# Relu of four experts split into two activations of 256 columns, with the part orders and fillers set anew

### What is the reference?

```python
h = tok(x)                     # (geom @ W.T + b).mean(-1): 64 tokens of 64
h = concatenate([h, txt], axis=1)            # 96 tokens, d = 64
h = h + ssm(layernorm(h))      # 4 linear state space layers, gelu, layernorm
h = h + ffn(layernorm(h))
h = h + attn(layernorm(h))     # 8 heads, keys j < i only
h = h + lstm(layernorm(h))

def ffn(x):                    # E = 16 experts, F = 128, K = 2
    gate_logits = x @ gate_w + gate_b
    topk_vals, topk_idx = top_k(gate_logits, K)
    topk_w = softmax(topk_vals)
    h = relu(einsum('bsh,ehf->bsef', x, w1) + b1)
    expert_out = einsum('bsef,efh->bseh', h, w2) + b2
    sel = take_along_axis(expert_out, topk_idx[:, :, :, None], axis=2)
    y = x + sum(topk_w[..., None] * sel, axis=2)
    return (y - mean(y)) / sqrt(var(y) + EPS) * gamma + beta

def lstm(x):
    def step(h, c, x_t):
        i_t = sigmoid(x_t @ U_i + b_i + h @ V_i)
        g_t = tanh(x_t @ U_c + b_c + h @ V_c)
        o_t = sigmoid(x_t @ U_o + b_o + h @ V_o)
        c_new = h * c + i_t * g_t
        return o_t * tanh(c_new), c_new
```

### Which lines change?

The activation of a group of four experts is split into two of 256 columns (`relu0` to `relu7`, 48 in all in place of 24). Both halves wait until all four products are in the bank, and the next four products wait for both halves. The tables of parts are set anew for all engines, with eight more rounds ahead of the recurrence (T0 128 in place of 120; the later chunks keep their distance to T0). Which parts VectorE runs between scan and product (DVE_MID) is changed too. The numbers of fillers, summed up over FILLS: ahead of T0 188 before and 189 after; in the six stretches of 16 steps 114, 77, 72, 63, 161, 220 before and 104, 75, 68, 71, 162, 214 after, that is 707 and 694 in the steps.

```diff
--- before.py
+++ after.py
@@ -51,50 +51,50 @@
 
 
 SSM_START = (0, 32, 38, 44, 50, 56)
-START = (0, 87, 103, 119, 135, 151)
-T0 = 120
+START = (0, 95, 111, 127, 143, 159)
+T0 = 128
 END = T0 + T
-AT_WEIGHTS = 40
-PE_SSM = dict(s1=9, t3=39, d1=11, t0=8, s3=29, d3=31, d2=21, t1=17, s0=0, d0=2, s2=19, t2=28)
-ACT_SSM = dict(c0=8, g3=31, c3=39, c2=28, g2=21, c1=17, g0=2, g1=10)
-DVE_SSM = dict(n1=21, n3=42, E2=28, b2=34, v2=32, E1=17, v3=42, v0=13, b0=15, n2=31, E3=38, v1=21, b1=22, b3=44, E0=7, n0=11)
-POOL_SSM = dict(w1=27, y3=44, y0=15, y1=25, w2=37, w0=18, y2=35, w3=47)
-PE_AT = dict(pt0=43, sc2=41, up2=23, sc0=40, pt2=44, wo=-3, pt3=44, z0=45, z1=45, db=31, x3=48, up7=30, dn2=31, sc1=40, x2=37, up3=23, gt=26, up0=20,
-             u0=38, u1=38, x1=17, sc3=41, pt1=43, dn0=24, xt1=39, lg=20, xt0=37, dn1=27, up5=26, dn3=31, up6=29, up1=20, up4=25, ao=46)
-ACT_AT = dict(u1=39, pt0=43, xt1=40, xt0=39, u0=38, e0=41, pt1=44, x2=37, relu0=21, z0=45, e3=42, gt=29, relu2=26, relu1=24, e1=41, z1=45, e2=41,
-              relu3=30, x3=48, th=21, x1=18)
-DVE_AT = dict(pn1=43, fn=15, ks=36, m0=40, mix1=28, r0=41, m1=41, ln=47, h3=46, pn0=42, r1=42, gn=35, ls=46, gs=34, h1=6, mix0=27, ga=20, y=31,
-              mix2=31, la=46, fa=7, ga_=34, fs=6, kn=36, ka=36, mix3=32)
-POOL_AT = dict(h2=48, k=48, red1=41, red0=35, gb=33, hb=42, g=46, l=51, f=17)
-PE_FIRST = dict(up0=45, z0=114, up3=49, dn0=51, pt1=109, kl=31, s0=0, pt0=108, t2=30, xt1=93, s1=2, up1=46, x1=43, kp3=0, x2=90, db=79, t3=36, kp6=30,
-                sc3=107, u1=94, kp5=18, up4=55, x3=119, d1=7, pt3=111, pt2=109, t1=8, dn1=57, dn3=81, kp4=12, q3=32, z1=114, up6=65, d0=0, in1=0,
-                s3=30, gt=61, sc1=103, lg=46, s2=13, xt0=91, in3=23, d3=31, d2=17, wo=39, in4=25, sc2=103, in2=15, q0=31, dn2=79, q1=31, q2=31, u0=93,
-                up5=57, sc0=96, up2=47, ao=116, up7=66, t0=1)
-ACT_FIRST = dict(gt=67, z0=114, c3=36, e0=101, x1=42, kl=33, xt1=100, e3=108, g2=18, c0=3, u1=96, relu1=53, e2=107, pt1=113, relu0=46, g1=5, e1=102,
-                 u0=95, in4=32, c1=13, kp4=17, relu2=61, c2=22, pt0=111, kp5=29, x3=119, g0=2, g3=33, z1=116, in2=13, th=49, x2=91, kp3=3, relu3=79,
-                 xt0=92)
-DVE_FIRST = dict(n0=8, ks=95, gn=94, fn=49, fa=48, b0=12, mix2=90, v1=18, kp5=30, b2=30, ga=56, ln=117, y2=27, mix1=86, b1=22, in3=16, r1=106, m1=104,
-                 fix=36, n1=17, v3=39, mix0=76, kp3=13, r0=105, n2=28, y=87, gs=91, pn0=105, h3=111, fs=47, y3=38, n3=38, m0=103, in2=15, kp6=31,
-                 kn=97, E1=16, v2=29, in5=39, y0=6, in1=11, y1=16, in4=22, h1=46, pn1=106, v0=10, la=114, E3=31, ls=112, mix3=90, kp4=22, E2=23,
-                 ga_=91, b3=40, red=90, E0=2, kl=31, ka=96)
-POOL_FIRST = dict(l=121, h2=98, gb=71, w1=17, ce1=13, w0=3, in3=14, f=53, ce2=13, w3=47, k=101, hb=51, heads=35, ho=42, w2=25, g=96, ce0=4)
-DVE_MID = ("pn1", "fn", "ks", "mix1", "m1", "pn0", "gn", "gs", "y", "fa", "ga_", "ka", "mix3")
+AT_WEIGHTS = 42
+PE_SSM = dict(t2=31, d0=5, d3=35, s2=22, s1=12, s0=2, s3=32, t0=10, d2=25, t1=20, t3=42, d1=15)
+ACT_SSM = dict(g2=30, c3=46, c2=35, c0=15, g3=39, c1=26, g1=20, g0=9)
+DVE_SSM = dict(E2=27, E1=18, v2=32, n1=21, v3=42, n3=41, v1=22, b1=24, b0=14, n0=11, b2=33, E0=7, n2=30, b3=44, E3=37, v0=11)
+POOL_SSM = dict(w1=43, y2=49, y1=41, w0=32, y0=30, w2=52, y3=60, w3=62)
+PE_AT = dict(xt0=39, gt=27, up7=30, lg=20, wo=5, x3=48, x2=37, db=31, sc2=41, up0=19, sc0=40, pt2=44, xt1=39, u0=38, z0=45, z1=45, pt0=43, sc3=41,
+             dn2=31, u1=38, pt3=44, up4=26, dn0=25, pt1=43, dn1=27, up2=24, ao=46, up3=24, up1=20, up6=29, sc1=40, up5=26, dn3=31, x1=17)
+ACT_AT = dict(pt0=44, e0=41, x1=18, x3=48, pt1=44, e1=41, relu6=30, xt1=40, u0=38, x2=37, relu4=27, z0=45, relu5=27, th=21, relu0=20, e2=42, e3=42,
+              relu7=30, relu1=23, relu2=24, z1=45, relu3=24, xt0=39, gt=29, u1=38)
+DVE_AT = dict(h3=46, ks=35, kn=36, mix3=32, ln=47, pn1=43, fn=16, fs=8, fa=12, y=31, h1=7, pn0=42, ls=46, mix1=29, r0=42, m0=40, mix0=28, r1=43,
+              ga=20, gn=35, m1=41, ka=35, la=46, mix2=31, gs=34, ga_=34)
+POOL_AT = dict(gb=34, red1=41, red0=39, f=24, k=49, hb=37, h2=47, g=46, l=55)
+PE_FIRST = dict(pt3=121, kp5=14, d3=32, up7=70, u0=98, up3=52, q0=34, d0=1, kp6=23, d2=20, z0=122, dn3=78, dn0=52, s0=0, sc1=110, t2=27, q1=38, kp4=1,
+                d1=13, x1=44, kp3=0, kl=26, up2=50, x3=127, x2=92, in3=32, in4=33, pt1=118, db=78, t1=14, xt1=97, sc0=108, up6=68, dn2=77, s2=16,
+                xt0=95, u1=101, wo=39, in2=27, q2=39, t0=12, up4=58, sc3=114, up1=46, dn1=64, s3=31, pt0=117, s1=12, sc2=112, in1=1, pt2=120, t3=35,
+                up5=58, q3=44, ao=124, z1=122, up0=45, lg=48, gt=56)
+ACT_FIRST = dict(u0=99, u1=100, g0=1, e1=114, x1=48, kp5=12, relu3=62, g3=30, relu2=59, x2=96, c2=15, kp4=6, g2=14, kl=29, relu4=63, c0=6, relu0=48,
+                 relu1=50, e0=105, c1=11, pt1=122, relu7=80, in4=34, in2=23, g1=10, x3=127, xt0=102, kp3=4, gt=62, c3=35, pt0=119, z0=123, xt1=103,
+                 relu5=71, e2=114, th=53, relu6=77, z1=124, e3=114)
+DVE_FIRST = dict(kp4=13, gs=88, red=84, E2=25, y3=34, kl=33, ga=53, kn=94, h1=44, gn=89, v2=29, kp3=1, mix0=74, h3=122, y2=25, E0=0, v0=9, ks=93,
+                 ls=122, ga_=88, E1=15, in2=16, b3=38, ln=126, r0=115, n1=18, in5=41, ka=93, r1=116, in4=31, n2=27, v1=18, mix2=83, y0=1, kp5=23,
+                 n3=35, fs=44, b1=19, b2=32, pn1=116, n0=5, mix1=76, in1=14, fa=45, b0=13, mix3=83, y=83, in3=18, fix=36, y1=16, m1=113, pn0=115,
+                 kp6=26, la=124, E3=32, v3=37, fn=49, m0=112)
+POOL_FIRST = dict(gb=77, ce0=14, heads=50, h2=111, w3=54, k=112, w2=30, ho=35, f=65, ce1=15, w1=22, l=133, ce2=19, hb=96, w0=0, g=108, in3=27)
+DVE_MID = ("mix3", "fs", "y", "mix1", "r0", "mix0", "r1", "ga", "gn", "gs", "ga_")
 FILL_AT = (40, 10, 4, 7, 0, 5, 8, 0)
-FILLS = ((0, 0, 0, 0, 4), (0, 17), (0, 2), (0,), (0,), (0,), (0,), (0, 0), (0, 30), (0,), (0,), (0,), (0, 0), (0, 0), (0,), (0, 0), (0,), (0, 0), (0,
-...
-         (2,), (20, 4, 10), (0, 0, 0), (1, 0), (9, 0, 0), (6, 0, 0), (16,), (21, 0, 0), (2, 0, 0), (1, 0, 0), (4, 0), (1,), (18, 0), (6,), (16,),
-         (16,), (0,), (16,), (16,), (12,), (16,), (18,), (16,), (8,), (14,), (16,), (16,), (18,), (16,))
+FILLS = ((0, 0, 0), (0, 0, 12, 0), (0,), (0,), (0,), (0,), (0,), (0,), (0,), (0,), (0,), (0,), (0, 1, 15), (0, 0), (0, 0, 21), (0,), (0, 3), (0,),
+...
+         0, 0, 0), (0, 0), (12,), (20,), (16,), (5,), (21, 0), (8, 0, 0), (0, 0, 0), (6, 0, 0), (7, 0, 1), (0,), (26, 10, 0), (2, 0, 0), (0, 0, 0),
+         (3, 6), (1,), (18, 0), (5,), (16,), (16,), (0,), (14,), (14,), (12,), (16,), (16,), (16,), (14,), (12,), (15,), (16,), (16,), (16,))
 
 
 def stages(first, ssm, others, g):
@@ -497,10 +497,10 @@
                 act.activation(gs[:, c, 3:4], gs[:, c, 2:3], ACT.Tanh, scale=0.5).then_inc(S("g_th"), 1)
 
             def relu(c, q):
-                act.wait_ge(S("up"), 8 * c + 2 * q + 2)
+                act.wait_ge(S("up"), 8 * c + q // 2 * 2 + 2)
                 if c >= 2 and q == 0:
                     act.wait_ge(S("dn"), 4 * c - 4)
-                act.activation(HR[:, c % 2, 512 * q:512 * q + 512], PS[:, 5, :], ACT.Relu).then_inc(S("hr"), 1)
+                act.activation(HR[:, c % 2, 256 * q:256 * q + 256], PS[:, 5, q % 2 * 256:q % 2 * 256 + 256], ACT.Relu).then_inc(S("hr"), 1)
 
             def gates_out(c):
                 act.wait_ge(S("g_t"), c + 1)
@@ -1105,7 +1105,7 @@
             def up(c, q):
                 if q % 2 == 0:
                     pe.wait_ge(S("x1_f"), c + 1)
-                    take(5, ("hr", 4 * c + q // 2 + 1))
+                    take(5, ("hr", 8 * c + q + 2))
                 for e in range(2 * q, 2 * q + 2):
                     i = mm(PS[:, 5, e % 4 * 128:(e % 4 + 1) * 128], W1[:, e, :], XF1[:, c, :], start=True, stop=True)
                 i.then_inc(S("up"), 1)
@@ -1123,7 +1123,7 @@
             def down(c, q):
                 if q % 2 == 0:
                     take(7, ("tw", 4 * c + q + 2))
-                pe.wait_ge(S("hr"), 4 * c + q + 1)
+                pe.wait_ge(S("hr"), 8 * c + 2 * q + 2)
                 for e in range(4 * q, 4 * q + 4):
                     for r in half:
                         i = mm(PS[r, 7, e % 8 * D:(e % 8 + 1) * D], HR[:, c % 2, e * 128 + r.start:e * 128 + r.stop], W2[:, e, :], start=True, stop=True)
```

### What does the profiler show before the change?

How to read it: one execution, slowest core, us unless ns; L and a number is a source line. 1 busy time by engine, 2 the same in 40 slices (tenths; PEclk the granted TensorE clock), 3 DMA queues, 4 the chain that set the end, 5 groups by cost and what they waited for, 6 DMA issues and landing times.

```text
span 238.0 us, 10777 instructions; the slowest of 8 cores (236.6 to 238.0 us)
## 1 busy us (share of the span) xinstructions
PE 223.4 (94%) x4421; PEld 184.1 (77%) x4421; DVE 137.5 (58%) x651; ACT 124.1 (52%) x505; POOL 77.2 (32%) x199
## 2 busy tenths in 40 slices
PE   8998999999999999999999999998998999889995
PEld 4777878877878778788788877877787787767874
DVE  5446554466854256466756685677648664744443
ACT  2111332234227634787568855885578646765442
POOL 2125544567360355303540254124421260000000
PEclk9999999999999999999999999999999999999999
DMA  5544000000000000000000000000000000000000
GB/s 132 147 120 143 35 6 0 6 6 0 4 3 3 3 0 3 3 4 4 3 8 4 3 3 10 3 6 3 6 3 3 4 10 3 3 3 7 5 3 6
DMA packets 2798, 4.25 MB, mean 18 GB/s; under 512 B 1085, under 2 KB 2365, under 8 KB 2621
## 3 DMA queue, kind: packets, MB, share of 16 engines
q1 hardware_dynamic: 2318, 3.17, 5.1%
q10 hardware_dynamic: 432, 0.39, 0.6%
HBM read 3.37 MB, written 0.20 MB: 15 GB/s over the span
## 4 chain that ended last, share of the span: by engine, by line
PE 67%; DVE 12%; ACT 12%; issue 5%; POOL 4%; ACTq 0%; DVEq 0%; POOLq 0%
PE PS L910 12%; PE PS L1110 9%; PE PS L1211 7%; PE PS L1129 4%; DVE Cc L788 4%; PE PS L1065 3%; PE PS L1045 3%; PE PS L919 3%; PE PS L1188 3%; PE PS L1144 3%; PE PS L963 3%; ACT Tc L564 2%; PE PS L1164 2%; ACT P L533 2%; ACT AB L560 2%
## 5 line engine op out<-in xcount | busy, mean ns | idle before, releaser
L910 PE MATMUL PS<-busy 128*128 128x128 bf16 x895 | 67.1, 220 | 0.0
L910 PEld LDWEIGHTS PS<-busy 128*128 128x128 bf16 x895 | 54.2, 99 | 3.9 <-issue 1.5
L243 POOL TENSOR_TENSOR stats<-stats,mhalf 128x1 f32<-128x1 f32 x43 | 24.0, 558 | 61.3 <-DVE stats L238 61.2
L788 DVE TENSOR_TENSOR_SCAN Cc<-AB 64x24 f32<-64x24 f32 x96 | 20.7, 216 | 34.6 <-ACT AB L560 33.5
L560 ACT ACTIVATE AB<-PS 64x16 f32<-64x16 f32 x96 | 17.8, 186 | 32.8 <-PE PS L1211 32.2
L1211 PE MATMUL PS<-HX,WM 128*32 128x8 f32 x768 | 28.7, 181 | 6.2 <-DVE HX L793 3.5
L1211 PEld LDWEIGHTS PS<-HX,WM 128*32 128x32 f32 x768 | 19.9, 109 | 18.7 <-DVE HX L793 9.8
L1110 PE MATMUL PS<-XF,WU 128*128 128x128 f32 x192 | 31.3, 292 | 0.0
L564 ACT ACTIVATE Tc<-Cc 64x8 f32<-64x8 f32 x96 | 20.5, 214 | 10.3 <-DVE Cc L788 5.0
L1110 PEld LDWEIGHTS PS<-XF,WU 128*128 128x128 f32 x192 | 24.6, 191 | 1.1
L793 DVE SCALAR_TENSOR_TENSOR HX<-TO,Tc 64x8 f32<-64x8 f32 x96 | 15.1, 158 | 15.6 <-ACT Tc L564 15.0
(11 more groups left out here) (184 smaller groups left out, 396.9 us busy)
## 6 DMA issues: line engine op xcount, KB each, us to landing
WM<-moew SPq DMA_DIRECT2D x1, 882.5 KB, 5.5
WU<-upw SPq DMA_DIRECT2D x1, 524.1 KB
WA<-attw SPq DMA_DIRECT2D x1, 518.0 KB, 5.6
XR<-xf SPq DMA_DIRECT2D x1, 384.0 KB, 5.9
WL<-layw SPq DMA_DIRECT2D x1, 256.0 KB, 5.4
WS<-ssmw ACTq DMA_DIRECT2D x1, 192.0 KB, 3.5
out<-O SPq DMA_DIRECT2D x6, 32.0 KB, 1.5
XR<-xf SPq DMA_DIRECT2D x1, 128.0 KB, 4.4
```

The costliest lines, as they stand in the source:

```text
L243: pool.tensor_tensor(st[:, 11:12], st[:, 10:11], mhalf[:, :], ALU.pow).then_inc(S(tag + "_rs"), 1)
L788: dve.tensor_tensor_scan(Cc[:, :, :].rearrange("p b k -> p (b k)"), ab[0], ab[1], 0.0, ALU.mult, ALU.add).then_inc(S("cc"), 1)
L910: mm(PS[:, 3, 384:512], busy[:, :], busy[:, :], start=False, stop=True, skip_group_check=True)
```

### How long did it take before?

| | us |
|---|---|
| device time, median of 3 (lowest, highest) | 242.38 (242.33, 242.39) |
| the profiled execution's device time | 239.77 |
| its span, slowest core (fastest core) | 238.0 (236.6) |
| TensorE busy | 223.4 |
| VectorE busy | 137.5 |
| ScalarE busy | 124.1 |
| GpSimd busy | 77.2 |

### What happened to the run time?

Run time went up by 1.7%.

| | us |
|---|---|
| before, median of 5 (lowest, highest) | 242.33 (239.91, 242.39) |
| after, median of 5 (lowest, highest) | 245.04 (244.81, 245.23) |
| ratio after / before, 95% interval | 1.0167 (1.0096 to 1.0237) |
| profiled execution of after: device time, span of the slowest core (fastest core) | 245.02, 243.2 (237.7) |

Slower, where faster was forecast, and outside the range. In a later comparison the kernel after took 244.86 us (244.68 to 245.25, 6 executions) against 239.85 us for the kernel before, ratio 1.0199 (1.0151 to 1.0247). The median of before in the first comparison is high: three of its five executions took 242.3 to 242.4 us, and wherever that kernel took 241.8 to 242.5 us in the later comparisons, a core of it, too, had a lower clock (mean 0.978 or 0.986, span 240 to 241 us in place of 237 to 238).

A forecast was written before the change was run, and what follows sets the result against it. TensorE was taken to set the pace, its matmuls and fillers on the chain of waits. 242.4 - 0.6 (shorter relu blocks) - 0.5 (fewer fillers) + 0.2 (new waits) gave 241.5 us, range 239.8 to 243.3 us.

The forecast's parts named there:

- The start of the sum: Time of the whole kernel before the change, from which the forecast subtracted its gains: 242.4 us.
- Nothing for the part ahead of the first step: Ahead of the recurrence's first step: same work, fillers 188 and 189, eight further rounds without cost; counted as zero.
- The price of the split: ScalarE relus: two halves take about 770 ns, 173 ns more; 24 groups add about 4.2 us, nearly all in idle time.
- The gain of the split: Three places in the recurrence with the long relu on the chain: a half there saves about 0.2 us each, 0.6 in all.
- The 0.2 us for new waits that the new order brings: Allowance for new waits from the new order of parts: 0.2 us given back, raising 241.3 to 241.5 us.
- The 0.5 us won by 13 fillers fewer, at 62 ns each,: TensorE fillers in the steps, 707 to 694: 0.8 us if all lie on the path, 0.5 us counted.
- The strongest way to the other side: Back-to-back halves block steps 770 ns instead of 597 at half of 24 groups: 2 us, giving 243.9 us; slower had 0.30.

### Why was the prediction wrong?

**The main cause of the outcome** is TensorE's granted clock, for which the prediction had no term. In each of the five executions of the kernel after that were timed, and in the six of a later comparison, at least one core had a mean clock under 0.99, 26 of 40 and 19 of 48 cores in all. In the traces the clock is at half (0.50, 1.2 GHz) for about 10 us, from 125 or from 177 us on. A core with that takes 151.3 us for the 96 steps, one without it 147.2, so it costs 4.1 us, and as the metric is the slowest of 8 cores, one such core is enough. With 20 fillers more in the steps of the key transposes no core has it, in 10 executions, and the time is 241.1 us in place of 245.0.

**What made the clock fall** is the new place of `up2` and `up3`, the matmuls of experts 4 to 7 of the next chunk. They are the only full-array matmuls of real work between a chunk's x2 transpose and its scores; the kernel after has them one step later, and its fillers do not make up for them (13 and 17 in the two runs behind which the clock falls in the trace, 35 and 19 in the other two). Put back, together with the relu half that frees their bank, with the split and all 883 fillers kept, the time is 239.8 us. Put late in the kernel before, which has no split, they bring that kernel to 252.0 us, with falls also in the two chunks whose fillers kept their number. The other 1.2 us, which the steps of undisturbed cores lost (147.2 against 146.0 us), comes back with the first of these moves.

**The start of the sum**, 242.4 us, held such a fall already, as far as the record shows: executions of the kernel before at 241.8 to 242.5 us had a core with a mean clock of 0.978 or 0.986, those without one took 239.9 us. From there 1.2 and 4.1 us lead to 245.2; measured were 245.0.

**Nothing for the part ahead of the first step**, since rounds cost nothing and work and fillers are the same there, was right: the first step starts at 87.5 to 89.0 us in both kernels.

**The price of the split**, put at 173 ns a group and 4.2 us of ScalarE time, nearly all of it hidden, was right in that it is hidden and wrong in size. With the split alone the steps take 145.9 us against 146.0; with the new tables they take 147.2 us with halves and with 512 columns alike. A half takes 383 ns, as forecast, but two in a row take 0.66 us together against 0.60 for the whole, as they overlap, so a group costs 0.06 us more. ScalarE's busy time for the relus grew by 1.4 us with the split alone (14.3 to 15.7 us on one core) and by 2.4 us in the kernel after, where some halves stand apart.

**The gain of the split**, 0.2 us at each of three places where the relu stands on the chain, was wrong: the split alone gave nothing. There the step waits for both halves, which stand on the chain for 0.53 to 0.55 us in place of 0.48. On an undisturbed core of the kernel after (core 7) no relu stands on the chain during the steps any more, and still its steps are 1.2 us longer. A piece on the chain tells what was waited for, not what a shorter piece brings.

**The 0.2 us for new waits that the new order brings** is the term of the sum that was mis-sized: without any fall of the clock the steps lost 1.2 us, and the lost time came back when three parts were moved.

**The 0.5 us won by 13 fillers fewer, at 62 ns each,** is the step that failed worst, in size and in kind. In size: 20 fillers more lengthened the steps by 0.3 us, 15 ns each, as part of them filled waits (TensorE was busy for 4.00 in place of 3.67 of 4 us where ten of them went). In kind: the fillers were counted as a cost by their total (707 to 694), while what they pay for, the clock, depends on where they stand; the loss of clock was put at nothing, and it was 4.1 us. The sums by 16 steps (114, 77, 72, 63 before, 104, 75, 68, 71 after) hid it, since they differ little; read step by step around the parts with half the array, they would have shown the run with 13. The Trainium skill, page "TensorE: Matmul & The Clock Gate", section "Part 1: The HAM clock gate", says that activity releases the throttle and that there are two levels; the traces agree with 0.50 and 1.00 in the rows. Its section "HAM oscillation — how this bites in real kernels" ties the fall to idle gaps while a DMA is awaited. Here TensorE was busy for 3.67 of the 4 us ahead of the fall, and its idle 0.33 us was a wait for VectorE's product in the step and not for a DMA; the measurement decides. The section "A second HAM failure mode: psum-queue depth-cycling" of that page names short idle pieces between groups of matmuls, which is nearer to this trace.

**The strongest way to the other side**, halves that run back to back and block steps for 2 us (243.9 us), had the right sign by the wrong mechanism, so that sign was luck. With the split alone, where the halves do run back to back, the pair takes 0.66 us and not 0.77, and the steps did not lengthen.

**Open**: why the same instructions bring a fall on some cores and executions and not on others; a core of the same execution with the same 3.67 of 4 us busy kept its clock. With the new tables and 512 columns the clock was lowered on 14 of 48 cores, with halves on 19 of 48 on the same chip; whether that difference is real can't be told from this. Nor was it separated whether the missing full-array matmuls or the missing busy time of about 0.3 us in 4 weighs more ahead of the fall, as each run changed both, nor whether the late relu half alone costs anything, as it was moved only together with `up2` and `up3`.

### What carries over to other kernels?

Before moving parts of a kernel whose TensorE runs fillers to hold its clock, list step by step what TensorE does, with the part of the array in use, and look for the leanest stretch. The total of fillers did not tell: with 883 of them this kernel took 245.0 us in one order and 239.8 us in another. In a result of many cores, look at the granted clock of each core first: a slowest core at 0.975 beside others at 0.997 is a different loss from a longer schedule, and "busy" doesn't show it. A part that frees a PSUM bank sets how early the next full-array matmuls can stand, so look at what a late half of an eviction does to TensorE's order, and not only at its price on ScalarE (here 0.06 us a group).

### What was not expected of the hardware?

- The granted clock fell to 0.50 for 10 us with TensorE busy for 3.67 of the 4 us before; shorter stretches occur too (core 1 of the kernel after, about 3.4 us, mean clock 0.989, span 240.6 us).
- 20 added fillers made the kernel 3.9 us faster and cost 0.3 us of steps.
- At half clock a 128x128 matmul of `up` took 421 ns in place of 275, not twice as long, but 114 matmuls were done in 10 us where a core of the same execution with its full clock did 204.
- An activation from PSUM of 256 columns took 383 ns and one of 512 took 597: 214 ns for the second 256. Two of 256 in a row took 0.66 us together.
